# Fusing stage and expert stage of a four-layer block: last batch as two half-width groups, earlier stores, early weights, sums in place

### Which function is being tuned?

```python
    x = x + jnp.tanh(g_ffn[2]) * _L2_ffn_ref(_layernorm(x, axis=-1), L2_ffn_router_weight, L2_ffn_e_score_bias, L2_ffn_gate_up_proj, L2_ffn_down_proj, L2_ffn_shared_gate_w, L2_ffn_shared_up_w, L2_ffn_shared_down_w)
    x = x + jnp.tanh(g_xattn[3]) * _L3_xattn_ref(_layernorm(x, axis=-1), ctx_1024, ctx_1024)
    x = x + jnp.tanh(g_ffn[3]) * _L3_ffn_ref(_layernorm(x, axis=-1), L3_ffn_wg, L3_ffn_shared_w1, L3_ffn_shared_w2, L3_ffn_expert_w1, L3_ffn_expert_w2)
...
        logits = x.astype(jnp.float32) @ wg.T
        gates = jax.nn.softmax(logits, axis=-1)
        w_topk, idx_topk = jax.lax.top_k(gates, TOPK)
...
        rank = jnp.arange(A) - starts[se]
        valid = rank < CAPACITY
        buf = jnp.zeros((NUM_EXPERTS, CAPACITY, H), x.dtype).at[se, rank].set(x[st], mode='drop')
        h = jnp.einsum('ech,efh->ecf', buf, expert_w1)
        x1, x2 = jnp.split(h, 2, axis=-1)
        out = jnp.einsum('ecf,ehf->ech', x1 * jax.nn.silu(x2), expert_w2)
        y = out[se, jnp.clip(rank, 0, CAPACITY - 1)]
        y = jnp.where(valid[:, None], y * sw[:, None].astype(y.dtype), 0.0)
        combined = jnp.zeros((T, H), x.dtype).at[st].add(y)
        return (shared_out + combined).reshape(B, S, H)
```

### Which lines change?

- The fusing stage works on five groups of 4, 4, 4, 2 and 2 tiles, not on four batches. Every operation of a group takes the group's width; the shared expert keeps its four full-width groups, the last of which waits for the fifth group's transposed rows.
- The steps of LOOSE sit closer together (slots at unit 14, not 16). A group's first stores stand ahead of the next group's statistics on GpSimd, and ORDER sets how many stores come between its other tasks.
- The weights of experts 0 to 5 (of a ring of 8) go to SBUF that the mixture of heads used for its weights; their loads are issued at the start of the fusing stage.
- The final sums are written to x itself, not to a ring of four tiles, so they wait for no output store.

```diff
+EARLY = 6
@@ mixture_and_last_layer
-    MIX = BATCH * N
+    GROUPS = ((0, 4), (4, 4), (8, 4), (12, 2), (14, 2))
+    GS = len(GROUPS)
+    MIX = GS * N
...
+        def start(a):
+
+            return GROUPS[a][0] if a < GS else TILES
+
+        def width(a):
+
+            return GROUPS[a][1] if a < GS else TPB
...
-        LOOSE = {"back": 1, "turn": 3, "hidden": 4, "output": 6, "last": 9, "logits": 10, "best": 11, "picked": 13, "ranks": 15,
-                 "slots": 16}
+        LOOSE = {"back": 1, "turn": 3, "hidden": 4, "output": 6, "last": 8, "logits": 9, "best": 10, "picked": 11, "ranks": 13,
+                 "slots": 14}
...
+        block.sync(g.load_experts)
...
+                    c = width(b) * P
-                    if i == 0 and b >= BATCH:
-                        pe.wait_ge(l_kept, b - BATCH + 1)
+                    if i == 0 and b >= GS:
+                        q = b - GS
+                        pe.wait_ge(l_kept, q + 1 if q < BATCH - 1 else GS)
...
-                    nc.tensor.matmul(ps_g[s][:, :], wg[:, u, :], xs, start=True, stop=True).then_inc(gate_made, 1)
+                    nc.tensor.matmul(ps_g[s][:, 0:c], wg[:, u, :], xs, start=True, stop=True).then_inc(gate_made, 1)
...
-            EARLY = 10
-            for a in range(BATCH):
-                rstd(a, 2 * a + 1)
-                if a == 0:
-                    pool.wait_ge(g.zeroed, g.zero_count)
-                if a >= 1:
-                    scatter(a - 1, 0, EARLY)
+            ORDER = ((0, 0, 0), (10, 20, 32), (10, 20, 32), (6, 10, 28), (4, 7, 16))
+            for a in range(GS):
+                first, second, third = ORDER[a]
+                if a == 1:
+                    pool.wait_ge(g.zeroed, g.zero_count)
+                if a == GS - 1:
+                    scatter(a - 2, ORDER[a - 1][2], 32)
+                if a >= 1 and a < GS - 1:
+                    scatter(a - 1, 0, first)
+                rstd(a, 2 * a + 1)
+                if a == GS - 1:
+                    scatter(a - 1, 0, second)
+                elif a:
+                    scatter(a - 1, first, second)
                 rstd(a, 2 * a + 2)
-                if a >= 1:
-                    scatter(a - 1, EARLY, TPB * K3)
-            scatter(BATCH - 1, 0, TPB * K3)
+                if a:
+                    scatter(a - 1, second, third)
+            scatter(GS - 1, 0, width(GS - 1) * K3)
@@ run_experts
+        def w(e):
+
+            return g.w_early[:, e % RING, :, :] if e % RING < EARLY else w_late[:, e % RING - EARLY, :, :]
...
-                after(sp, t_made, e - RING + 1)
-                sp.dma_start(w[:, e % RING, :, :], weights[e, :, :, :]).then_inc(w_loaded[e % RING], 16)
+                if e >= EARLY:
+                    after(sp, t_made, e - RING + 1)
+                    sp.dma_start(w(e), weights[e, :, :, :]).then_inc(w_loaded[e % RING], 16)
...
-                    after(act, out_stored[t % 4], t // 4 * 16)
-                    nc.scalar.copy(done[:, t % 4, :], ps_1[n % 2][:, 0, 0:D]).then_inc(sum_kept, 1)
+                    nc.scalar.copy(g.x[:, t, :], ps_1[n % 2][:, 0, 0:D]).then_inc(sum_kept, 1)
...
-                after(dve, out_stored[t % 4], t // 4 * 16)
-                nc.vector.tensor_tensor(done[:, t % 4, :], got[:, r, 0, :], g.x[:, t, :], ALU.add).then_inc(added, 1)
+                nc.vector.tensor_tensor(g.x[:, t, :], got(t)[:, 0, :], g.x[:, t, :], ALU.add).then_inc(added, 1)
@@ load
+    def load_experts(sp):
+        for e in range(EARLY):
+            sp.dma_start(g.w_early[:, e, :, :], arrays["l3_experts"][e, :, :, :]).then_inc(g.w_early_loaded[e], 16)
+    g.load_experts = load_experts
```

More of the change, by code:

```diff
@@ L486, in mixture_and_last_layer, with batch_of, chain_of, l_chain_of @@
         scattered = [sem(f"scattered{s}") for s in range(2)]
-        SCATTERED = TPB * K3 * 16
-        CHAIN = 14 + 2 * TPB
-        L_SUBTRACTED, L_PICKED, L_RANKS_READ, L_CHAIN = 2, 3 + 2 * TPB, 8 + 2 * TPB, 11 + 3 * TPB
+        def start(a):
+            return GROUPS[a][0] if a < GS else TILES
+        def width(a):
+            return GROUPS[a][1] if a < GS else TPB
+        def batch_of(a):
+            return start(a) // TPB
+        def chain_of(b, n=0):
+            return 14 * b + 2 * start(b) + n
+        def l_chain_of(a, what=None):
+            at = {None: 0, "subtracted": 2, "picked": 3 + 2 * width(a), "ranks read": 8 + 2 * width(a)}[what]
+            return 11 * a + 3 * start(a) + at
+        def scattered_before(a):
+            return sum(width(i) * K3 * 16 for i in range(a) if i % 2 == a % 2)
+        def x_of(a):
+            lo = start(a) if a < GS else (a - GS) * TPB
+            return g.x[:, lo:lo + width(a), :].rearrange("p j d -> p (j d)")
         SOFT_1, SOFT_2, BEST, WEIGHTS, SPLIT = 2, 3, 4, 8, 11
@@ L533, in turn_next @@
             def turn_next(b):
-                pe.wait_ge(xn_made, (b + 1) * TPB)
+                pe.wait_ge(xn_made, start(b + 1))
                 after(pe, comb_kept, b)
-                for j in range(TPB):
+                for j in range(width(b)):
                     last = nc.tensor.transpose(side[:, j * P:(j + 1) * P], xn[:, j, :], g.ident)
@@ L556, in turn_back @@
                 if bank is turn:
-                    after(pe, l_chain, (group - 1) * L_CHAIN + L_RANKS_READ)
-                for j in range(TPB):
+                    after(pe, l_chain, l_chain_of(group - 1, "ranks read") if group else 0)
+                for j in range(width(group)):
                     last = nc.tensor.transpose(bank[:, j * P:(j + 1) * P], delta[:, j * P:(j + 1) * P], g.ident)
@@ L562, in context_turn @@
             def context_turn(a):
-                pe.wait_ge(cx_xn_made, (a + 1) * TPB)
+                pe.wait_ge(cx_xn_made, start(a + 1))
                 pe.wait_ge(x_added, a + 1)
-                for j in range(TPB):
+                for j in range(width(a)):
                     last = nc.tensor.transpose(turn[:, j * P:(j + 1) * P], cx_xn[:, j, :], g.ident)
@@ L570, in context_hidden @@
                 pe.wait_ge(cx_kept, a + 1)
-                nc.tensor.matmul(turn[0:KEYS, :], g.ctx_t[:, a, :], cx_t[:, :], start=True, stop=True).then_inc(cx_h_made, 1)
+                nc.tensor.matmul(turn[0:KEYS, 0:width(a) * P], g.ctx_t[:, batch_of(a), :], cx_t[:, 0:width(a) * P], start=True, stop=True).then_inc(cx_h_made, 1)
             def context_output(a):
                 pe.wait_ge(cx_hid_made, a + 1)
-                for j in range(TPB):
-                    last = nc.tensor.matmul(turn[:, j * D:(j + 1) * D], cx_hid[:, j * P:(j + 1) * P], w["ctx_rows"][:, a, :],
+                for j in range(width(a)):
+                    last = nc.tensor.matmul(turn[:, j * D:(j + 1) * D], cx_hid[:, j * P:(j + 1) * P], w["ctx_rows"][:, batch_of(a), :],
                                             start=True, stop=True)
@@ L580, in last_turn @@
             def last_turn(a):
-                pe.wait_ge(l_xn_made, (a + 1) * TPB)
+                pe.wait_ge(l_xn_made, start(a + 1))
                 pe.wait_ge(cx_added, a + 1)
-                for j in range(TPB):
+                for j in range(width(a)):
                     last = nc.tensor.transpose(turn[:, j * P:(j + 1) * P], rows[:, a % 2, j, 0, 0:D], g.ident)
@@ L588, in last_logits @@
                 pe.wait_ge(l_kept, a + 1)
-                for j in range(TPB):
-                    last = nc.tensor.matmul(turn[:, j * E3:(j + 1) * E3], l_xt[:, a, j, :], w["l3_wg"], start=True, stop=True)
+                for j in range(width(a)):
+                    last = nc.tensor.matmul(turn[:, j * E3:(j + 1) * E3], l_xt[:, start(a) + j, :], w["l3_wg"], start=True, stop=True)
                 last.then_inc(l_logits, 1)
             def ranks(a):
-                pe.wait_ge(l_chain, a * L_CHAIN + L_PICKED)
+                pe.wait_ge(l_chain, l_chain_of(a, "picked"))
                 pe.wait_ge(before_made, a + 1)
-                for j in range(TPB):
+                for j in range(width(a)):
                     at_j = turn[:, j * E3:(j + 1) * E3]
@@ L647, in _ @@
                         ranks(a)
-                    if b > BATCH and i == 1:
+                    if b > GS and i == 1:
                         after(pe, x_added, b - 1)
@@ L655, in _ @@
                         after(pe, delta_made, b)
-                    nc.tensor.matmul(sum_t[:, :], w["moe_wd" if b < BATCH else "l3_wd"][:, u, :], hidden[:, (k - 1) % 2, :], start=i == 0,
+                    c = width(b) * P
+                    nc.tensor.matmul(sum_t[:, 0:c], w["moe_wd" if b < GS else "l3_wd"][:, u, :], hidden[:, (k - 1) % 2, 0:c], start=i == 0,
                                      stop=i == n - 1).then_inc(summed, 1)
-            pe.wait_ge(x_added, 2 * BATCH - 1)
-            turn_back(2 * BATCH - 1, side)
+            pe.wait_ge(x_added, GS + BATCH - 1)
+            turn_back(GS + BATCH - 1, side)
         @block.scalar
@@ L666, in keep_next @@
                 after(act, up_made, (b - 1) * N)
```

(51 more changed lines are left out.)

217 lines of the change are left out of this document (114 added, 103 removed).

### What did one profiled run look like?

One profiled execution on the slowest core, in us unless ns is written; L12 is line 12 of the kernel. 1 busy time (PEld: TensorE's weight loads), 2 busy tenths in 40 slices (PEclk: granted clock), 3 DMA queues, 4 the chain that ended last, 5 costly groups with the idle time before them and its releaser, 6 DMA issues. The chain is left out here.

```text
span 1603.2 us, 24333 instructions
## 1 busy us (share of the span) xinstructions
PE 1360.4 (85%) x7206; PEld 912.2 (57%) x7206; DVE 1042.5 (65%) x2472; ACT 590.7 (37%) x1368; POOL 622.2 (39%) x625
## 2 busy tenths in 40 slices
PE   3997999799799979967998699789988972499994
PEld 2785456346445644645884378644443431499994
DVE  5885978986787789666774567565766542144443
ACT  1553145025214512523552255324444451144440
POOL 4553742671374267143000300000055667355551
PEclk9997999999899999976997799889999996699998
DMA  7910000000000000000000000000011100577766
GB/s 244 414 75 1 1 1 1 1 1 2 1 1 0 0 1 0 1 1 1 1 0 1 0 1 0 1 0 1 1 48 50 55 30 16 198 267 276 287 242 243
DMA packets 42379, 98.77 MB, mean 62 GB/s; under 512 B 8534, under 2 KB 24634, under 8 KB 41640
## 3 DMA queue, kind: packets, MB, share of 16 engines
q1 hardware_dynamic: 31272, 83.36, 13.9%
q0 software_dynamic: 8704, 13.17, 2.4%
q10 hardware_dynamic: 2304, 1.05, 0.2%
HBM read 67.06 MB, written 35.23 MB: 64 GB/s over the span
## 5 line engine op out<-in xcount | busy, mean ns | idle before, releaser
L1350 PE MATMUL moh_ring<-sb_moh_wp,moh_x_t 128*128 128x512 f32 x480 | 226.5, 617 | 29.8 <-DVE moh_prod L1578 28.8
L1578 DVE TENSOR_TENSOR moh_prod<-moh_ring,moh_gated 128x512 f32<-128x512 f32 x240 | 157.6, 683 | 29.9 <-PE moh_ring L1350 23.8
L1350 PEld LDWEIGHTS moh_ring<-sb_moh_wp,moh_x_t 128*128 128x128 f32 x480 | 88.8, 197 | 133.2 <-DVE moh_prod L1578 70.2
L989 POOL DMA_INDIRECT buffers<-mx_rows,mx_slot_u x128 | 125.1, 977 | 40.4 <-issue 40.4
L1374 PE MATMUL moh_ring<-moh_k_t,moh_q_t 128*128 128x512 f32 x256 | 134.1, 610 | 0.2 <-DVE moh_prod L1578 0.2
L1637 POOL TENSOR_TENSOR moh_half<-moh_spread 128x640 f32<-128x640 f32 x32 | 49.2, 1536 | 216.3 <-DVE moh_spread L1563 216.2
L1473 ACT ACTIVATE moh_probs<-moh_ring,moh_ntop 128x512 f32<-128x512 f32 x128 | 88.0, 688 | 117.1 <-DVE moh_ntop L1595 116.8
L1182 DVE TENSOR_TENSOR ex_hid<-ex_ps,ex_sil 128x480 f32<-128x480 f32 x64 | 42.1, 657 | 136.3 <-PE ex_ps L1101 113.3
L1595 DVE TENSOR_REDUCE moh_ntop<-moh_ring 128x1 f32<-128x512 f32 x128 | 88.2, 689 | 63.3 <-PE moh_ring L1374 62.3
L402 POOL TENSOR_TENSOR norm<-norm,consts 128x1 f32 (+1 forms) x48 | 26.2, 547 | 239.2 <-DVE norm L370 239.2
L1101 PE MATMUL ex_ps<-ex_x_t,ex_w 128*128 128x160 f32 x768 | 116.9, 302 | 0.5 <-DMA ex_w<-in_l_experts 0.5
(11 more groups left out here) (387 smaller groups left out, 3047.0 us busy)
## 6 DMA issues: line engine op xcount, KB each, us to landing
ex_w<-in_l_experts SPq DMA_DIRECT2D x64, 576.0 KB, 6.3
chosen<-zero_rows SPq DMA_DIRECT2D x16, 512.0 KB, 15.6
ex_w<-chosen SPq DMA_DIRECT2D x16, 512.0 KB, 8.0
buffers<-no_tokens SPq DMA_DIRECT2D x10, 772.0 KB, 23.8
ex_rows<-buffers SPq DMA_DIRECT2D x16, 482.5 KB, 4.0
sb_moh_wp<-in_moh_wp SPq DMA_DIRECT2D x1, 3840.0 KB, 17.3
buffers<-mx_rows,mx_slot_u POOLq DMA_INDIRECT x128, 2.4
chosen<-ex_out,ex_rows POOLq DMA_INDIRECT x80, 4.7
```

The lines of the kernel that those rows point to most:

```text
L989: nc.gpsimd.indirect_dma_start(g.buffers[:, :], bass.IndirectOffsetOnAxis(ap=slot_u[:, s, j, k:k + 1], axis=0), rows[:, s, j, k, :], None, ...
L1350: nc.tensor.matmul(ring[n % 3][:, :], x_t[:, j, :], w["moh_wp"][:, kind * ME + e, :], start=True, stop=True).then_inc(projected, 1)
L1578: nc.vector.tensor_tensor(prod[:, e, :].rearrange("p (h d) -> p h d", h=MH), ring[n % 3][:, :].rearrange("p (h d) -> p h d", h=MH), gated[ ...
```

### How long did it take before?

| | |
|---|---|
| median of 3 runs | 1600.46 us (1599.7 to 1606.79) |
| profiled execution | 1605.06 us, span 1603.2 us |
| busy: TensorE / VectorE / ScalarE / GpSimd | 1360.4 / 1042.5 / 590.7 / 622.2 us |

### What was predicted before the run?

Where the change acts, GpSimd's queue of indirect stores, one per 1.28 to 1.30 us, was taken as the bound. Last store -11.7, early weights -2.5 and sums -4 made -18.2: 1582.3 us, 8 times in 10 between 1571 and 1595.

### Faster or slower?

The edit cost 0.95% of the run time.

The changed kernel takes 1621.52 us (median of 4 runs, 1618.4 to 1624.07) against 1603.62 us for the kernel before, taken beside it: ratio 1.0095, 95% interval [1.0068, 1.0121]. It is slower by 0.95% by this ratio (the two medians alone differ by 1.1%); 1582 us was forecast.

The account below looks back on a forecast made before the run.

Parts of the forecast that it names:

- the stores that begin sooner are free, they only empty GpSimd's queue: GpSimd's queue before the last slots: earlier groups' stores start sooner and are done by then; no cost was given.
- a half-width group takes 38 to 39 us, two cost 16 us more than one full: Fusing stage, last batch: streaming halves, the 12 to 14 us of routing, context chain and table switches hardly; 77 us against 61.
- the final chain on two tiles saves 6 us: Chain up to the last slots: works on two tiles, not four, saving about 6 us; last slots at 1343.8.
- -11.7: Last store of the last batch: at about 1364.7 instead of 1376.4, a change of -11.7 us.
- 16 stores behind the last slots instead of 32: GpSimd after the last slots: only 16 stores remain, 20.5 us, where 32 took 41 us.
- The slice of zeros: TensorE during the last batch's 32 stores: the profile was said to show a slice of zeros there.
- -2.5 us for the early weights and -4 for the sums in place: Experts' start: rows land some 2 us sooner, -2.5; final sums: VectorE's 8.9 us of output-store waits go, gathers limit, -4.
- The rival named, half-width groups that take 60 us each (1624 us): Last batch's groups: bound by latencies, last slots 50 us later, last store some 30 later, about 1624 us; slower given 0.07.

### Why was the prediction wrong?

The main cause of the slowdown is the new schedule (the steps moved to earlier units, and stores put ahead of the next group's statistics on GpSimd), not the halving: with the last batch kept as one full-width group, and the new step places and store order, the kernel had a ratio of 1.0098 to the kernel before; with the old step places and store order it had 0.9977. With the last batch as two halves the same two schedules gave 1.0095 and 0.9976. So the schedule costs 1.2% either way, the halving costs and gains nothing on balance, and the rest of the change (early weights, sums in place) gains 0.23%. The forecast gain of 1.1% failed twice: the schedule stood in it at nothing, and the two half-width groups at half of their cost, so even with the old schedule only 0.24% was left.

- **Claim: the stores that begin sooner are free, they only empty GpSimd's queue.** This step failed. The prediction gave the rearranged schedule no price, and the schedule (this order and the new step places of the next point) turned the sign. GpSimd takes up its tasks in the program's order, and the layer normalisation of a group needs a 1 us operation from it. With ten stores put ahead, a variance finished at 1239.98 was taken up at 1244.77, right behind the tenth store; 4.8 us of the following waits, 8.6 us on ScalarE, 8.1 on VectorE and 8.3 on TensorE, come from that. Added to the new step places on four full-width groups, this order raised the ratio from 1.0052 to 1.0098. The plainest case: half-width groups and old step places with 10 stores ahead of a batch's second normalisation (8 in the last group) had a ratio of 0.9976, and the same kernel with 20 stores there (11 in the last group; a variance waited 11.5 us for GpSimd) had 1.0134. The stores gained nothing by their early start: ahead of the last slots GpSimd stood idle for 10.2 us in the changed kernel, but with the old order it already did so for 4.7 us.
- **Not in the prediction: the steps moved closer together.** With the new places alone, four full-width groups went from a ratio of 0.9977 to 1.0052, the larger part (0.75%) of the schedule's 1.2%. Moving "picked" to unit 11 put it on the unit in which VectorE splits the routing weights. In the kernel with four full-width groups and the whole new schedule TensorE then waited 2.8 us for VectorE and ran the next 3 us at a granted clock of 0.50, so 7.6 us passed between two gate matmuls that had been 3.7 apart. With the new places alone, 7.7 and 6.4 us passed there in two groups, which makes at most 6.6 of the 11.3 us by which the last slots came later.
- **Claim: a half-width group takes 38 to 39 us, two cost 16 us more than one full.** Mis-sized. With the old schedule they took 50.3 and 41.9 us, 31.8 more than the 60.35 of the full one. TensorE was busy for 36.6 and 30.4 us of them, where the full-width group has 54.1 of busy time and 6.2 of idle; the halves have 25.2 us idle together. That this comes from the routing, the context chain and the table loads, which happen per group, is argued from the program and not tested by a run. The first half also carries the four-tile chain of the batch before, which the estimate left out. And it runs at a lower mean granted clock, 0.86 against 0.97.
- **Claim: the final chain on two tiles saves 6 us.** It saved 11.1 with the old schedule (40.0 against 51.1 us from the shared expert's first matmul to the last slots), in an execution in which the granted clock was 1.00 there against 0.97, and 8.8 in the changed kernel. Together with the point above the slots come 19.5 us later with the old schedule, not 10, and that uses up what the 16 stores fewer save. The prediction's own terms also give 10 - 20.5 = -10.5 us there and not -11.7; it left out the 1.7 us from the slots to the first store (1333.78 to 1335.45).
- **Claim: 16 stores behind the last slots instead of 32.** Right: they ran from 1376.48 to 1398.6 in the changed kernel, 22.1 us, one pause of 2.25 us in them. The slice of zeros in which the prediction saw TensorE meanwhile is not in the profile, but the pause is: 47.4 us before the first experts' rows, 26.6 in the changed kernel.
- **Claim: -2.5 us for the early weights and -4 for the sums in place.** Right in size. In the changed kernel the way from the last store to the first expert took 9.6 us and not 11.6, and from the first gather to the end 30.4 and not 34.0; VectorE's wait for output stores fell from 8.9 us to none. With these two parts alone the kernel took 1605.07 us beside 1607.7 for the kernel before, ratio 0.9977 [0.9964, 0.9991]; its trace has the 3.3 us of the end and 0.7 of the start, and the rest of the start's gain shows only with the two half-width groups. Why is open.
- **The rival named, half-width groups that take 60 us each (1624 us), gave nearly the measured time, in part by luck.** The first took 57.0 us, but the second 42.1, and 13.6 us of the 43.5 by which the last slots came later lay in full-width groups, 5.0 in the second and 8.6 in the third, which this rival does not touch.

What stays open: the step places and the store order were separated on full-width groups only, and of the new step places only the unit with two tasks was looked at in the traces. It explains at most 6.6 of their 11.3 us; where the rest goes is open, and it wasn't tried whether moving "picked" alone to unit 12 would be enough.

### What carries over to other kernels?

Before work is put ahead on an in-order queue, look for short operations behind it on which other engines wait: ten stores of 1.28 us ahead of a 1 us normalisation step delayed it by 4.8 us, and three engines waited over 8 us. A chain of small steps laid over a pipeline has a budget per unit; write down which unit holds which engine's work, and check a moved step against all other lists that share the engine. Halving the last piece to shorten what follows it pays only if what is repeated per piece costs less than the part of the tail that it removes: here 31.8 - 11.1 = 20.7 us against the 19.5 that 16 stores fewer saved.

### What did the runs show of the hardware?

TensorE's granted clock fell to about half after some pauses of 2 to 3 us, and not after others. In the kernel with half-width groups, the old step places and the old order on GpSimd, these windows cover one normalisation step:

```profile
1270.00:1274.20 4.20, 2.96 (x13) 2.21 (x13) 3.18 (x17) 0.00 (x0) 1.33 (x2) 1.00 0.10 34
1274.20:1276.60 2.40, 0.01 (x1) 0.00 (x0) 0.85 (x3) 1.42 (x4) 1.50 (x4) 1.00 0.00 0
1276.60:1280.00 3.40, 3.34 (x11) 2.62 (x12) 0.93 (x4) 1.44 (x3) 2.79 (x3) 0.56 0.14 43
```

TensorE stands for 2.4 us, and for the 3.4 us after it the mean granted clock is 0.56. The pair of 256-column matmuls took 0.59 us before the pause and 1.06 after it, in that run's timeline:

```profile
1273.18 0.59 PE L653 MATMUL mx_ps_g<-mx_x_t,sb_moe_wg 128*128 128x256 f32 x2
...
1277.82 1.06 PE L653 MATMUL mx_ps_g<-mx_x_t,sb_moe_wg 128*128 128x256 f32 x2
```

In the kernel with four full-width groups and only the step places new, a pause of the same kind had no such effect:

```profile
1214.40:1217.30 2.90, 0.02 (x1) 0.02 (x1) 2.73 (x9) 1.98 (x4) 2.29 (x3) 1.00 0.27 94
1217.30:1220.00 2.70, 2.70 (x20) 1.59 (x21) 1.22 (x2) 0.08 (x1) 2.09 (x3) 1.00 0.24 81
```

TensorE was busy for 0.02 of 2.9 us, and the granted clock stayed 1.00. So a wait of a few microseconds can cost more than itself; what decides it is not shown here. The mean granted clock of 0.86 and 0.92 in the two half-width groups, against 0.97 in the full one, makes this a part of their cost, whose size no run separates. The Trainium skill, page "TensorE: Matmul & The Clock Gate", section "Part 1: The HAM clock gate", says that "the default state is throttled, and activity releases the throttle", and lists two states, 1.2 and 2.4 GHz. The first of these two traces agrees, in that the same matmuls take 0.59 us before the pause, 1.06 after it, and 0.59 again at 1280.96.
